# An LSTM step in three new forms: f and g in one scale, the low half of h by a scan, products of i early

**Profiler page.** One profiled execution on the slowest core, in us unless ns is written; L12 is line 12 of the kernel. 1 busy time (PEld: TensorE's weight loads), 2 busy tenths in 40 slices (PEclk: granted clock), 3 DMA queues, 4 the chain that ended last, 5 costly groups with the idle time before them and its releaser, 6 DMA issues.

```text
span 1881.0 us, 111282 instructions
## 1 busy us (share of the span) xinstructions
PE 1807.7 (96%) x45655; PEld 1605.0 (85%) x45655; DVE 1543.4 (82%) x13319; ACT 855.9 (46%) x5545; POOL 121.8 (6%) x404
## 2 busy tenths in 40 slices
PE   9999999999999999999999999999999999999999
PEld 8888888888888888888888888888888888888888
DVE  7888888888888888888888888888888888888885
ACT  4564444444444444444444444444444444444442
POOL 0000000000000000000000000000000000000000
PEclk9999999999999999999999999999999999999999
DMA  3300000000000000000000000000000000000000
GB/s 134 97 26 4 4 7 4 7 4 4 6 4 7 4 4 7 4 6 4 7 4 4 7 4 7 4 4 7 4 7 4 4 7 4 7 4 7 4 4 7
DMA packets 8448, 20.85 MB, mean 11 GB/s; under 512 B 1280, under 2 KB 5760, under 8 KB 7552
## 3 DMA queue, kind: packets, MB, share of 16 engines
q1 hardware_dynamic: 7504, 13.60, 2.2%
q10 hardware_dynamic: 432, 0.13, 0.0%
HBM read 11.63 MB, written 2.10 MB: 7 GB/s over the span
## 4 chain that ended last, share of the span: by engine, by line
DVE 44%; PE 41%; ACT 10%; issue 5%; DVEq 0%; PEldq 0%
PE gates L860 16%; DVE gates L676 8%; DVE gates L660 8%; ACT gates L371 7%; PE gates L878 7%; DVE to L692 7%; PE gates L867 6%; DVE addend L672 5%; DVE hh L697 4%; DVE gates L693 3%; DVE gates L688 3%; PE acc_lg L904 2%; PE up_rt L898 2%; PE gates L886 2%; DVE hid_rt L645 2%
## 5 line engine op out<-in xcount | busy, mean ns | idle before, releaser
L878 PE MATMUL gates<-hh,wh_lo 128*128 128x24 f16 x8184 | 783.1, 183 | 0.0
L878 PE MATMUL gates<-hh,wh_hi 128*128 128x24 f16 x8184 | 783.1, 183 | 0.0
L878 PEld LDWEIGHTS gates<-hh,wh_hi 128*128 128x128 f16 x8184 | 549.4, 96 | 0.0
L878 PEld LDWEIGHTS gates<-hh,wh_lo 128*128 128x128 f16 x8184 | 548.3, 95 | 0.0
L371 ACT ACTIVATE gates<-gates 128x4 f32<-128x4 f32 x1024 | 161.8, 158 | 825.2 <-DVE gates L660 824.8
L860 PEld LDWEIGHTS gates<-hh,wh_lo 128*128 128x128 f16 x8184 | 271.6, 96 | 266.6 <-DVE hh L697 264.7
L886 PE MATMUL gates<-hh,wh_small 128*128 128x2 f16 x8184 | 489.0, 164 | 0.0
L860 PE MATMUL gates<-hh,wh_lo 128*128 128x24 f16 x8184 | 380.3, 184 | 68.7 <-DVE hh L697 14.0
L660 DVE TENSOR_TENSOR_SCAN gates<-part_fac,gates 128x8 f32<-128x8 f32 x2048 | 295.6, 179 | 157.8 <-PE gates L867 132.4
L867 PE MATMUL gates<-hh,wh_hi 128*128 128x4 f16 x8184 | 370.3, 171 | 0.0
L886 PEld LDWEIGHTS gates<-hh,wh_small 128*128 128x128 f16 x8184 | 349.4, 96 | 0.0
(11 more groups left out here) (231 smaller groups left out, 2592.4 us busy)
## 6 DMA issues: line engine op xcount, KB each, us to landing
sw_sb<-sw SPq DMA_DIRECT2D x6, 512.0 KB, 4.0
rw_sb<-rw SPq DMA_DIRECT2D x2, 1024.0 KB, 5.7
rw_sb<-rw SPq DMA_DIRECT2D x4, 512.0 KB, 3.7
x_sb<-xT SPq DMA_DIRECT2D x1, 1920.0 KB, 9.5
outT<-osb SPq DMA_DIRECT2D x15, 128.0 KB, 2.2
wh_sb<-wh SPq DMA_DIRECT2D x2, 512.0 KB, 4.3
wx_sb<-wx SPq DMA_DIRECT2D x1, 1024.0 KB, 6.8
x_sb<-xT SPq DMA_DIRECT2D x1, 128.0 KB, 4.6
```

Of the source, the lines that this page charges most:

```text
L878: mm(copies(q, m, LOW_COPIES)[:, :, :, 1], part, hh[:, c, half:half + 1, :].broadcast_to([P, LOW_COPIES, B]), start=False, stop=False, ski ...
```

**Old kernel.**

- time before, median of 3 runs: 1883.25 us (1883.18 to 1883.3)
- span of the profiled execution: 1881.0 us
- PE busy: 1807.7 us (96%)
- DVE busy: 1543.4 us (82%)
- ACT busy: 855.9 us (46%)
- chain that ended last: DVE 44%, PE 41%, ACT 10%, issue 5%

**Reference program.**

```python
# x: (2, 1024, 256); cond: (2, 256) is the first h; c starts at zero
xW = einsum('ntd,dk->tnk', x, Wx) + b                 # (1024, 2, 1024)
def step(h, c, xw_t):
    a = xw_t + h @ Wh                                 # (2, 256) @ (256, 1024)
    i, f, o = (sigmoid(a[:, j*256:(j+1)*256]) for j in range(3))
    g = tanh(a[:, 768:])
    c = f * c + i * g
    h = o * tanh(c)
x = x + all h
# then a mixture of experts on x: 2 shared (silu) and 8 routed (gelu), top 2
x = x + mixture(x, cond)
```

**Modification.** The seeds of f and g are multiplied by a further 4096, and 4096 h_hi (by a ScalarE activation) takes the place of h_hi in their high products, so both columns have one scale and their sum is a plain reduction of pairs. The low half of h, 4096 (h - h_hi), comes from a 16-element scan over four terms for each element: tanh(c) times (tanh(o) + 1), less h_hi, times 4096. For this, c's tanh and tanh(o) + 1 are kept in SBUF side by side. On VectorE the copy of o's seeds goes from before h_hi to the end of the step, and the copy of i's seeds goes ahead of the scan; the f32 h follows the scan. On TensorE the two products that are run while h_lo is awaited belong to i instead of o.

```diff
@@ -115,10 +115,9 @@
         i_sum, o_sum = (parts[q].rearrange("p (c j) -> p c j", j=PARTS)[:, :, PARTS - 1] for q in (I, O))
         gf_seed = gates.rearrange("p (q n) -> p q n", n=BANK)[:, 0:O, 0:HC * PARTS]
 
-        g_sum, f_sum = (beside(q, HC * PARTS) for q in (G, F))
+        g_sum, f_sum = (beside(q, HC) for q in (G, F))
         tf = beside(F, HC, BESIDE + 32)
         fac, cs = (beside(I, HC * 3, BESIDE + 32 * j).rearrange("p (c j) -> p c j", j=3) for j in (0, 1))
-        tc = beside(I, HC, BESIDE + 64)
 
         xw_first = [xw_next[:, 0:TT], up_rt[:, 0:TT]]
 
@@ -164,24 +163,26 @@
         scale = sb("scale", [P, 4, 3])
         tops, s_wh, s_wx, s_xin = scale[:, 0, :], scale[:, 3, 0:1], scale[:, 3, 1:2], scale[:, 3, 2:3]
 
-        sc = sb("sc", [P, 7])
-        unit, two_unit, to_tanh, half_lo, s_wh_lo, wh_g, wh_g_lo = (sc[:, j:j + 1] for j in range(7))
+        sc = sb("sc", [P, 8])
+        unit, two_unit, to_tanh, half_h, s_wh_lo, wh_g, wh_g_lo, to_tanh_lo = (sc[:, j:j + 1] for j in range(8))
+        seed_unit = sb("seed_unit", [P, GATES])
         xw_scale = sb("xw_scale", [P, 2])
 
         largest = sb("largest", [P, MAX_OF])
         first_banks = (*(gates[:, q * BANK:(q + 1) * BANK] for q in (G, F)), up_sh, up_rt, xw_next, gates[:, O * BANK:(O + 1) * BANK])
         wh_times_lo = xw[:, TS * GATES:TS * GATES + KC * H4].rearrange("p (k n) -> p k n", k=KC)
-        hw0 = sb("hw0", [P, GATES])
-        hh = sb("hh", [P, KC, 2, B], F16)
-        h_lo, h_hi = hh[:, :, 0, :], hh[:, :, 1, :]
+        hw0, hw_zero = sb("hw0", [P, GATES]), sb("hw_zero", [P, GATES])
+        h_in = sb("h_in", [P, HC, 4], F16)
+        h_out = sb("h_out", [P, 2, HC, 4], F16)
+        h_fac = sb("h_fac", [P, HC, 4])
+        h_hi, h_hi_lo = h_in[:, :, 2], h_out[:, 1, :, 3]
+        tc, to1 = h_fac[:, :, 1], h_fac[:, :, 2]
         h32 = sb("h32", [P, 2, HS, HC])
         seeds = sb("seeds", [P, 2, HS, GATES, PARTS])
 
-        part_fac = sb("part_fac", [P, HC, PARTS])
         addend = sb("addend", [P, HC, 3])
         c_now = sb("c_now", [P, HC])
         to = sb("to", [P, HC])
-        to1 = sb("to1", [P, HC])
 
 
         tpart = sb("tpart", [P, NE])
@@ -220,10 +221,11 @@
         s_lw0, s_eye, s_warm = sem("first_half_of_wh_loaded"), sem("eye_loaded"), sem("zeros_ready")
         s_row, s_one, s_top = sem("maxima_in_one_row"), sem("largest_of_all"), sem("largest_on_all_partitions")
         s_xwp0, s_xwc0 = sem("first_xw_product"), sem("first_xw_copied")
-        s_hhi, s_hlo = sem("h_hi_ready"), sem("h_lo_ready")
+        s_hhi, s_hlo, s_hhl = sem("h_hi_ready"), sem("h_lo_ready"), sem("h_hi_times_lo_ready")
 
         s_mul, s_mulio, s_sum, s_tanh = sem("f_g_multiplied"), sem("i_o_multiplied"), sem("f_g_c_summed"), sem("f_o_c_tanh")
         s_scan, s_seeded = sem("scan_operands_ready"), sem("i_seeds_in_place")
+        s_oseed = sem("o_seeds_in_place")
         s_piece, s_staged, s_added = sem("piece_of_steps_done"), sem("piece_staged"), sem("h_added_to_x")
         s_xt = sem("tile_copied")
         s_xwp, s_xwe = sem("xw_product"), sem("xw_copied")
@@ -297,8 +299,9 @@
 
             def stage(q, first):
 
-                g.tensor_tensor(seeds[:, q % 2, :, :, 1].rearrange("p s g -> p (s g)"), xw[:, first],
-                                unit.broadcast_to([P, HS * GATES]), ALU.mult).then_inc(s_staged, 1)
+                g.tensor_tensor(seeds[:, q % 2, :, :, 1], xw[:, first].rearrange("p (s g) -> p s g", g=GATES),
+                                seed_unit[:].rearrange("p (o g) -> p o g", o=1).broadcast_to([P, HS, GATES]),
+                                ALU.mult).then_inc(s_staged, 1)
 
             def piece(q, tile):
 
@@ -310,7 +313,7 @@
                 pool.wait_ge(s_piece, 2 * q + 2)
                 g.tensor_tensor(h_part[:, q % 2].rearrange("p k (s b) -> p k s b", b=B),
                                 h32[:, q % 2, :, :].rearrange("p s (k b) -> p k s b", b=B),
-                                half_lo.rearrange("p (k s b) -> p k s b", k=1, s=1).broadcast_to([P, KC, HS, B]),
+                                half_h.rearrange("p (k s b) -> p k s b", k=1, s=1).broadcast_to([P, KC, HS, B]),
                                 ALU.mult).then_inc(s_added, 1)
                 pool.wait_ge(s_added, 2 * q + 1)
                 g.tensor_tensor(x_new[:, :, q * HS * B:(q + 1) * HS * B], h_part[:, q % 2],
@@ -323,7 +326,7 @@
                 take_back(pool, s_piece, 2 * PIECES)
                 take_back(pool, s_added, 2 * PIECES)
 
-            pool.wait_ge(s_scale, 5)
+            pool.wait_ge(s_scale, 8)
             stage(0, slice(GATES, (HS + 1) * GATES))
             for q in range(PIECES):
                 piece(q, 0)
@@ -357,22 +360,20 @@
                     act.wait_ge(s_hi, 4)
                 activation(dst, src, ACT.Identity, scale=by).then_inc(s_hi, 1)
 
-            act.wait_ge(s_scale, 6)
+            act.wait_ge(s_scale, 8)
             by_unit = nc.scalar.alloc_register("by_unit")
             nc.scalar.reg_load(by_unit, to_tanh[0:1, :].bitcast(U32))
-
-            def last_of(sums):
-
-                return sums.rearrange("p (c j) -> p c j", j=PARTS)[:, :, PARTS - 1]
-
-            def lstm(s):
+            by_unit_lo = nc.scalar.alloc_register("by_unit_lo")
+            nc.scalar.reg_load(by_unit_lo, to_tanh_lo[0:1, :].bitcast(U32))
+
+            def lstm(s, n, final=False):
 
                 act.wait_ge(s_sum, 3 * s + F_OF)
-                activation(tf, last_of(f_sum), ACT.Tanh, scale=by_unit).then_inc(s_tanh, 1)
+                activation(tf, f_sum, ACT.Tanh, scale=by_unit_lo).then_inc(s_tanh, 1)
 
                 act.wait_ge(s_sum, 3 * s + G_OF)
-                activation(addend[:, :, 0:2], last_of(g_sum).rearrange("p (c o) -> p c o", o=1).broadcast_to([P, HC, 2]),
-                           ACT.Tanh, scale=by_unit).then_inc(s_scan, 1)
+                activation(addend[:, :, 0:2], g_sum.rearrange("p (c o) -> p c o", o=1).broadcast_to([P, HC, 2]),
+                           ACT.Tanh, scale=by_unit_lo).then_inc(s_scan, 1)
 
                 act.wait_ge(s_mulio, 2 * s + I_OF)
                 activation(fac[:, :, 1], i_sum, ACT.Tanh, scale=by_unit).then_inc(s_scan, 1)
@@ -382,6 +383,10 @@
 
                 act.wait_ge(s_sum, 3 * s + C_OF)
                 activation(tc, cs[:, :, 2], ACT.Tanh, scale=0.5).then_inc(s_tanh, 1)
+
+                if not final:
+                    act.wait_ge(s_hhi, n + 2)
+                    activation(h_hi_lo, h_hi, ACT.Identity, scale=LO).then_inc(s_hhl, 1)
 
             def first_tile(s):
 
@@ -422,7 +427,7 @@
                 activation(x_part[0][:], x_sb[:, :, (tile + 2) * TT:(tile + 3) * TT], ACT.Identity, scale=s_xin).then_inc(s_parts, 1)
 
             for s in range(TS):
-                lstm(s)
+                lstm(s, s)
                 first_tile(s)
                 if s == SPLIT_HI[0]:
                     split_hi(0)
@@ -432,7 +437,7 @@
             for it in range(1, NT):
                 xw_at = xw[:, (it + 1) * (TS * GATES):(it + 2) * (TS * GATES)].rearrange("p (t g) -> p t g", g=GATES)
                 for s in range(TS):
-                    lstm(s)
+                    lstm(s, it * TS + s, it == NT - 1 and s == TS - 1)
                     mixture(s, xw_at)
                     if s == SPLIT_HI[1] and it < NT - 1:
                         split_hi(it)
@@ -485,12 +490,14 @@
             v.memset(x_part[1][:], 0.0).then_inc(s_warm, 1)
             link(v.memset(wx_part[1][:, 0, 0:BESIDE], 0.0))
             link(v.memset(seeds[:], 0.0))
-            link(v.memset(part_fac[:, :, 0], 0.0))
-            link(v.memset(part_fac[:, :, 1], 1.0 / LO))
             link(v.memset(ones[:], 1.0))
+            link(v.memset(hw_zero[:], 0.0))
             link(v.memset(c_now[:], 0.0))
-            link(v.memset(half_lo, 0.5 / LO))
-            link(v.memset(hh[:], 0.0))
+            link(v.memset(half_h, 0.5))
+            link(v.memset(h_in[:], 0.0))
+            link(v.memset(h_in[:, :, 0], -1.0))
+            link(v.memset(h_fac[:], 0.0))
+            link(v.memset(h_fac[:, :, 3], -LO))
             dve.wait_ge(s_lw0, 16)
             v.tensor_reduce(wmax[:, 0:1], wh_sb[:, 0, :], AX.X, ALU.max, apply_absolute_value=True).then_inc(s_setup, 1)
             dve.wait_ge(s_lw, 16)
@@ -512,7 +519,12 @@
             for dst, by in ((wh_g, 2.0), (wh_g_lo, 2.0 * LO), (s_wh, 1.0), (s_wh_lo, LO), (unit, 2.0)):
                 v.tensor_scalar(dst, scale[:, 2, 0:1], 2.0 ** 13 * by, None, ALU.mult).then_inc(s_scale, 1)
             link(v.tensor_scalar(two_unit, scale[:, 2, 0:1], 2.0 ** 15, None, ALU.mult))
-            v.reciprocal(to_tanh, two_unit).then_inc(s_scale, 1)
+            v.tensor_scalar(seed_unit[:, 0:O * HC], scale[:, 2, 0:1].broadcast_to([P, O * HC]), LO * 2.0 ** 14, None,
+                            ALU.mult).then_inc(s_scale, 1)
```

(65 more changed lines are left out.)

**Forecast.** Latency, not throughput, was taken to bound each of 1,024 steps. -22 + 16 + 3 = -3 ns a step (-3 us), with 8 us back, net +5, less some 3 if the reduction is shorter: about 1885 us, range 1861 to 1908.

**Effect.** Change in run time: +5.7%.

The changed kernel took 1991.16 us (1990.45 to 1991.72, 4 runs), the kernel before 1883.26 us beside it. The ratio is 1.057, with an interval of 1.0555 to 1.0585: 108 us slower, or 105 ns for each of the 1,024 steps. The profiled execution had a span of 1989.6 us and a mean granted clock of 0.997 of full speed.

A forecast was written before the change was run, and what follows sets the result against it.

The forecast's parts named there:

- which have no row: TensorE, ahead of the high products: two more waits, named as standing against the faster case, given no size.
- ends when h_lo ended: VectorE, low half of h: 16-element scan starts 0.22 us behind h_hi, takes 200 ns against 162, so ends no later.
- A reduction should save about 22 ns a step: VectorE, pair sum of f on the path: scan of 179 ns becomes a reduction, priced by a 156 ns copy.
- i's products, two matmuls earlier: TensorE: i's products end two matmuls earlier, so i does not hold the cell scan back; no gain counted.
- c's tanh in SBUF: ScalarE, on the path: tanh into SBUF 174 ns against 0.16 us into PSUM; some 16 ns lost, perhaps 3 in h_hi's read.
- the copy of o's seeds leaves the place ahead of h_hi: VectorE: nothing comes of it, since h_hi already starts only 0.03 us after c's tanh ends.
- 8 us come back: VectorE's 410 ns product L645 stands 0.07 us later, ahead of the f sum: 120 x 0.07 = 8 us lost.

**Why the prediction was wrong.**

The forecast was 1885 us (1861 to 1908) and the time was 1991.2. **The main cause is TensorE's wait for ScalarE's new copy, which is an instruction of its own ahead of the high products, together with a low half of h that comes 0.04 us later and so sits just under it.** The evidence: with both results still waited for but counted on one semaphore the changed kernel took 1966.4 us; with the subtraction in place of the scan alone 1986.6; with both of these and c's tanh in PSUM again 1905.6, which is 86 of the 108 us. With TensorE's two waits merely exchanged, so that the one standing alone was for the later result, it took 2045.5. The second cause is c's tanh, now in SBUF: moved there alone in the kernel before, it cost 25 us (1908.5), where 19 ns a step had been forecast.

- **The two more waits of TensorE ahead of the high products, "which have no row", were the step that failed.** They were named and then priced at nothing. The profile doesn't count waits as busy, but the gap is there to be read: before, the first high product started 0.058 us after the low half ended. Afterwards it started 0.144 us after ScalarE's copy ended (0.417 to 0.561), with the low half done at 0.465 or, with one wait less on VectorE, at 0.41. Of the two waits only the one for ScalarE's copy costs anything: with the other, for i's seeds, kept and the copy counted on the scan's semaphore, the high products start 0.057 us after the scan ends, as close as before. The Trainium skill, "Perfetto Trace Analysis", section "Sequencer-only Instruction (DRAIN, etc)", draws an instruction that the sequencer handles alone as one behind which the next is fetched and decoded only once it is through. Its section "Tensor Engine Instruction (MATMUL, LD_WEIGHTS)" draws those as decoded first and then waiting in a queue. The trace agrees: 0.144 us from ScalarE's copy, or 0.146 from the scan with the waits exchanged, against 0.057 to 0.058. A second wait that was long satisfied, added to the kernel before, cost nothing (1883.4 us).

- **That the scan for the low half "ends when h_lo ended" was wrong.** It was expected to start at 0.22 us after h_hi and to end when the subtraction did; it started at 0.273 and ended at 0.465 instead of 0.423. The length was well guessed (200 ns forecast, 192 measured). The start was not, and for the same reason: the scan waits for two semaphores. With one of them moved two operations ahead it started at 0.224, and ended at 0.41. That alone moved the time by only 4 us, and the median step of 1.887 us not at all, since TensorE's wait set the high products. The copy of i's seeds ahead of the scan, on the other hand, costs nothing: with it behind the scan the scan still started at 0.272 (1991.6 us).

- **"A reduction should save about 22 ns a step" was wrong.** The pair sum as a reduction was priced like a copy, at 156 ns, and took 175 where the scan took 179. By the medians of all steps f's tanh starts 0.209 us behind the start of the sum instead of 0.214, so 5 ns were saved. The Trainium skill, "VectorE: DVE Perf Modes", section "Rules for kernel authors", calls a reduction on the hot path the slowest operation of the engine. At this size the trace differs: it is 4 ns shorter than the scan, 175 against 179, though 19 ns longer than the copy that it was priced by.

- **That i's products, two matmuls earlier, no longer hold the cell scan back was right, and no gain.** By the medians of all steps i's last product is counted 0.076 us before i's tanh starts, and 0.024 us before it in the kernel before. But the cell scan came 0.012 us later behind f's tanh (0.401 against 0.389). ScalarE's tanh of g started 0.125 us behind that of f instead of 0.109, and i's follows it and is now the last thing that the cell scan needs: it ends at 1.420, VectorE's product with f's tanh at 1.407, where before the two ended at 1.337 and 1.339. g's high products, whose moving operand's elements now lie 8 and 32 bytes apart and were contiguous before, are longer by the profile, 187 ns against 174, which fits the later tanh of g; they were not tried alone.

g's high products (28 columns) of the kernel before (L867) and of the changed kernel (L882), from the groups by form:

```profile
L867 PE MATMUL gates<-hh,wh_hi 128*128 128x28 f16 x4092 | 254.8, 174 | 0.0
...
L882 PE MATMUL gates<-h_out,wh_hi 128*128 128x28 f16 x4092 | 271.6, 187 | 0.0
```

- **c's tanh in SBUF was read the right way, and a little small.** Forecast were 19 ns a step; put in SBUF alone in the kernel before, it cost 25 us (1908.5), some 24 ns a step. That the copy of o's seeds leaves the place ahead of h_hi brought nothing, as forecast: with it back there, and the other seed copy and the early products as before too, the changed kernel took 1991.6 us against 1991.2. The Trainium skill, "ScalarE: Activation LUTs", section "Step-by-step: what each stage is for", says that PSUM is ScalarE's lower-latency port; the trace agrees with 158 ns against 173 for the same tanh.

- **"8 us come back" behind VectorE's 410 ns product was wrong: next to nothing came back.** The forecast was that this product, in 120 of the steps, would push the sum of f back by 0.07 us. In the trace of the changed kernel the median step with it and the median step without it are both 1.887 us, as they are both 1.787 before; the means are 1.895 and 1.892, or 0.4 us over the 120 steps. The sum of f itself comes 0.073 us later, behind the later high products, so the later product does not hold it back.

The 20 ns a step that remain in the kernel at 1905.6 us lie in high products at 0.489 instead of 0.481 and in a cell scan 0.401 instead of 0.389 us behind f's tanh, by its timeline. The first goes with the subtraction for the low half, which takes 169 ns instead of 162, and the second with g's high products, which take 187 ns there too. What is left of the change there are the strided halves of h, the operations on them, and the reductions; they were not taken apart.

**What to carry to other kernels.**

Count the semaphores in front of each instruction on the path. Where two results from two engines are needed, let both count up one semaphore; where that can't be done, find out which wait stands alone (in these kernels the one written last), and let it be the one that is reached first. And when undoing a suspect gives nothing back, ask what arrives just beside it: here going back from the scan alone was worth 5 us and nothing in the median step, the one semaphore alone 25, and both together, with some 25 for the tanh, 86. Look at the median step too: 4 or 5 us of 1,024 steps can lie in a few long ones.

**What was unexpected of the hardware.**

- A wait that stands alone ahead of a matmul and its weight load put 0.144 to 0.146 us between the end of what it waited for and the product, against 0.057 for a wait on the weight load itself; it started 0.037 us after ScalarE's copy had ended and took 51 ns, and 0.03 of the 0.144 lay between the weight load and the matmul (0.529 and 0.561), which start together otherwise (0.519 and 0.525).
- On VectorE a second wait, ahead of the scan, made it start 0.102 us after h_hi's end (0.171 to 0.273) instead of 0.053.
- A reduction of 8 elements to 4 takes 175 ns, nearly the 179 of a scan over the same 8.
- ScalarE's identity from f16 to f16 in SBUF, with its 4 elements 8 bytes apart, takes 213 ns, where its tanh from PSUM to SBUF takes 175 to 178.
